# Cross-attention weighing with four heads side by side, the ones product on sums made by GpSimd, and a new order of the opening

## The diff under test

A key tile's weights of all four heads now stand together, and a step of `weigh` makes the value products of four heads in the four column groups, into one bank for the unit. The ones products move to a new step `sum_weights`: GpSimd first adds the weights of two key tiles (32 additions of 128x512 float32 over the four units), and TensorE multiplies the sums by the ones, twice a unit. The weights' buffer holds two key tiles in place of four tiles of two heads, so an exponential waits for the addition that read its place. The copies of the sums are made by two instructions a unit in place of four. The row of ones is set unit by unit, by VectorE. In the order of the transfers x comes first, and the context's stacks come later; two small activations are added that use Silu and Exp ahead of the first step that needs each. The order of all engines' steps is new throughout; a few stretches of it are shown.

```diff
+        def ready_silu():
+            act.wait_ge(s_els, 1)
+            nc.scalar.activation(table[:, 0:1], els[:, 0:1], ACT.Silu)
+        def ready_exp():
+            act.wait_ge(s_els, 1)
+            nc.scalar.activation(table[:, 1:2], els[:, 1:2], ACT.Exp)
...
-    wgt = mem.view("scores", [P, 2, LT, L])
+    wgt = mem.view("scores", [P, 2, HU, L])
+    added = [mem.view("v", [P, HU, L]), sb("added", [P, HU, L])]
...
-        pair, r = divmod(j, PAIR)
-        return 2 * pair + r % 2, r // 2
+        return j % HU, j // HU
...
-        def weigh(u, j):
-            h, lt = tile(j)
-            assert h % 2
+        def weigh(u, lt):
             if lt == 0:
-                if u == 0 and j == 1:
-                    pe.wait_ge(s_cst, 2)
+                pe.wait_ge(s_vT, u + 1)
+                after(pe, s_vc, u - 1)
+                if u == 0:
                     pe.wait_ge(before.s_z, before.z_all)
-                if j == 1:
-                    pe.wait_ge(s_vT, u + 1)
-                after(pe, s_vc, 2 * (u - 1) + h // 2 + 1)
-            pe.wait_ge(s_exp, SLOTS * u + j + 1)
-            bank = pv[h // 2]
-            for g in (h - 1, h):
-                nc.tensor.matmul(bank[g * DQ:(g + 1) * DQ, :], vT[:, u, lt, g, :], wgt[:, g % 2, lt, :],
-                                 start=(lt == 0), stop=(lt == LT - 1))
-            for g in (h - 1, h):
-                q = (g + HU // 2) % HU
-                ins = nc.tensor.matmul(bank[q * DQ:(q + 1) * DQ, :], ones32[:], wgt[:, g % 2, lt, :],
+            pe.wait_ge(s_exp, SLOTS * u + HU * (lt + 1))
+            for h in range(HU):
+                ins = nc.tensor.matmul(pv[u % 2][h * DQ:(h + 1) * DQ, :], vT[:, u, lt, h, :], wgt[:, lt % 2, h, :],
                                        start=(lt == 0), stop=(lt == LT - 1))
-            ins.then_inc(s_pv if lt == LT - 1 else s_wd, 1)
+            ins.then_inc(s_wd, 1)
+        def sum_weights(u, half):
+            if u == 0 and half == 0:
+                pe.wait_ge(s_cst, 1)
+                pe.wait_ge(before.s_ags, 2 * before.S)
+            if half == 0:
+                after(pe, s_on, u)
+            pe.wait_ge(s_add, HU * (2 * u + half + 1))
+            for h in range(HU):
+                ins = nc.tensor.matmul(total[h * DQ:(h + 1) * DQ, :], ones32[:], added[half][:, h, :],
+                                       start=(half == 0), stop=(half == 1))
+            ins.then_inc(s_sum, 1)
...
         def exponential(u, j):
             h, lt = tile(j)
-            if lt == LT - 1:
-                after(act, s_pv, 2 * u + j // PAIR)
-            elif 2 * u + j // PAIR > 0:
-                act.wait_ge(s_wd, (LT - 1) * (2 * u + j // PAIR - 1) + lt + 1)
+            after(act, s_wd, LT * u + lt - 1)
+            spent = 2 * u + lt // 2
+            if spent:
+                act.wait_ge(s_add, HU * (spent - 1) + h + 1)
             act.wait_ge(s_scT, SLOTS * u + j + 1)
-            nc.scalar.activation(wgt[:, h % 2, lt, :], scoreT[j % 2][:], ACT.Exp, scale=SCALE).then_inc(s_exp, 1)
+            nc.scalar.activation(wgt[:, lt % 2, h, :], scoreT[j % 2][:], ACT.Exp, scale=SCALE).then_inc(s_exp, 1)
...
-        def copy_sums(u, pair):
-            act.wait_ge(s_pv, 2 * u + pair + 1)
-            after(act, s_on, u)
-            after(act, s_wsp, u)
-            mine = slice(pair * HALF, (pair + 1) * HALF)
-            others = slice((1 - pair) * HALF, (2 - pair) * HALF)
-            nc.scalar.activation(val[mine, :], pv[pair][mine, :], ACT.Copy)
-            nc.scalar.activation(wsum[others, :], pv[pair][others, :], ACT.Copy).then_inc(s_vc, 1)
+        def copy_sums(u):
+            act.wait_ge(s_wd, LT * (u + 1))
+            act.wait_ge(s_sum, 2 * (u + 1))
+            after(act, s_z, u)
+            nc.scalar.activation(wsum, total[:], ACT.Copy)
+            nc.scalar.activation(val, pv[u % 2][:], ACT.Copy).then_inc(s_vc, 1)
...
+        def add_weights(u, half, h):
+            if u == 0 and half == 0 and h == 0:
+                pool.wait_ge(before.s_ags, 2 * before.S)
+            pool.wait_ge(s_exp, SLOTS * u + HU * (2 * half + 1) + h + 1)
+            after(pool, s_sum, 2 * u + half - 1)
+            nc.gpsimd.tensor_tensor(added[half][:, h, :], wgt[:, 0, h, :], wgt[:, 1, h, :], ALU.add).then_inc(s_add, 1)
...
+        def ones_row(u):
+            nc.vector.memset(stk_c[KS:KS + 1, u, :, :], 1.0).then_inc(s_ones, 1)
...
-            self_load_weights(2); self_load_ls(); self_load_x(0); self_load_weights(0); self_load_weights(6)
-            self_load_weights(1); self_load_weights(3); self_load_weights(7); self_load_scales()
-            self_load_weights(4); self_load_weights(5); cross_load_ctx(1); cross_load_ctx(0); self_load_x(1)
...
+            self_load_x(0); self_load_ls(); self_load_weights(0); self_load_weights(1); self_load_weights(2)
+            self_load_weights(4); self_load_weights(3); self_load_weights(5); self_load_weights(6)
+            self_load_weights(7); self_load_x(1); cross_load_ctx(1); self_load_scales(); cross_load_ctx(0)
...
-            cross_stack_x(0, 1); cross_stack_x(1, 1); cross_maxima_row(0); self_load_down_scales()
-            cross_stack_x(2, 0); cross_stack_x(2, 1); cross_maxima_row(1); cross_stack_x(3, 1)
-            cross_stack_x(3, 0); cross_maxima_row(2); cross_maxima_row(3); ffn_store(0); ffn_store(1)
...
+            self_move_qk(7, 1); self_move_o(5, 1); cross_stack_x(0, 0); cross_stack_x(0, 1)
+            cross_stack_x(1, 1); cross_stack_x(1, 0); cross_maxima_row(0); self_load_down_scales()
+            cross_stack_x(2, 0); cross_stack_x(3, 1); cross_stack_x(2, 1); cross_stack_x(3, 0)
+            cross_maxima_row(1); cross_maxima_row(2); cross_maxima_row(3); ffn_store(0); ffn_store(1)
...
+            cross_scores_T(0, 7); cross_scores_T(0, 8); cross_weigh(0, 1); cross_scores(1, 6)
+            cross_scores(1, 7); cross_scores_T(0, 9); cross_scores_T(0, 10); cross_scores(1, 8)
+            cross_scores_T(0, 11); cross_scores(1, 9); cross_scores(1, 10); cross_scores(1, 11)
+            cross_scores(1, 12); cross_scores_T(0, 12); cross_scores(1, 13); cross_sum_weights(0, 0)
+            cross_scores(1, 14); cross_scores(1, 15); cross_scores_T(0, 13); cross_scores_T(0, 14)
...
+            self_aggregate_rsqrt(7, 1); self_scale_gate(7, 1); self_row_rsqrt(1); cross_add_weights(0, 0, 0)
+            cross_add_weights(0, 0, 1); cross_x_low(2); cross_x_low(3); cross_add_weights(0, 0, 2)
+            cross_add_weights(0, 0, 3); cross_add_weights(0, 1, 0); cross_add_weights(0, 1, 1)
+            cross_add_weights(0, 1, 2); fw.decode(pool, 8, 3); fw.decode(pool, 9, 3)
```

More of the change, by code:

```diff
@@ L1224, in widen @@
             after(act, s_inv, u)
[L1225 to L1229, removed]
+            nc.scalar.activation(wide[:], inverse[:].unsqueeze(3).broadcast_to([P, LT, HU, DQ]),
                                  ACT.Copy).then_inc(s_wide, 1)
@@ L1238, in gpsimd @@
         pool.wait_ge(s_cst, 1)
-        nc.gpsimd.memset(stk_c[KS:KS + 1, :, :, :], 1.0).then_inc(s_cst, 1)
+        nc.gpsimd.memset(pick[:], 0.0).then_inc(s_cst, 1)
         pool.wait_ge(s_cst, 2)
[L1242 to L1248, removed]
+        nc.gpsimd.affine_select(out=pick[:], in_=pick[:], compare_op=ALU.not_equal, fill=1.0, base=0,
+                                pattern=[[-DQ, HU]], channel_multiplier=1).then_inc(s_cst, 1)
         def ctx_low(u):
@@ new lines, in _ @@
+            self_project_out(4, 0, 2); self_project_out(4, 0, 3); self_aggregate(6, 0)
+            self_project_out(4, 1, 0); self_project_out(4, 1, 1); self_project_out(4, 1, 2)
+            self_project_out(4, 1, 3); self_aggregate(6, 1); self_project_out(5, 0, 0)
+            self_project_out(5, 0, 1); self_project_out(5, 0, 2); self_project_out(5, 0, 3)
+            self_project_out(5, 1, 0); self_project_out(5, 1, 1); self_project_out(5, 1, 2)
+            self_project_out(5, 1, 3); self_scores(7, 0); self_project(7, 2, 0); self_project(7, 2, 1)
@@ new lines, in _ @@
+            self_project_out(7, 0, 1); self_project_out(7, 0, 2); cross_scores(1, 0)
+            cross_transpose_maxima(0); self_project_out(7, 0, 3); cross_scores(1, 1)
+            self_project_out(7, 1, 1); self_project_out(7, 1, 2); self_project_out(7, 1, 3)
+            cross_scores_T(0, 0); cross_scores(1, 2); cross_scores(1, 3); cross_scores_T(0, 1)
+            cross_scores_T(0, 2); cross_scores_T(0, 3); cross_scores_T(0, 4); cross_scores_T(0, 5)
+            cross_weigh(0, 0); cross_scores(1, 4); cross_scores_T(0, 6); cross_scores(1, 5)
@@ new lines, in _ @@
+            cross_scores(3, 5); cross_weigh(1, 2); cross_scores_T(1, 15); cross_scores(3, 6)
+            cross_scores(3, 7); cross_scores_T(2, 0); cross_weigh(1, 3); cross_scores_T(2, 1)
+            cross_scores_T(2, 2); cross_scores(3, 8); cross_scores(3, 9); cross_scores_T(2, 3)
+            cross_sum_weights(1, 1); cross_weigh(2, 0); cross_scores_T(2, 4); cross_scores_T(2, 5)
```

(54 more changed lines are left out.)

731 lines of the change are left out of this document (330 added, 401 removed).

## What the kernel has to compute

```python
qh = q.reshape(B, h, dq, Lq)            # h = 8, dq = 32, Lq = Lk = 512
kh = k.reshape(B, h, dq, Lk)
vh = v.reshape(B, h, dv, Lk)
qk = jnp.einsum('bhdq,bhdl->bhql', qh, kh) * scale
sm = jax.nn.softmax(qk, axis=-1)
ret = jnp.einsum('bhql,bhdl->bhdq', sm, vh)
x = _layernorm(x + gamma * ret)
```

## The kernel as it stood

| what | value |
|---|---|
| time, median of 3 runs | 404.26 us (403.05 to 409.44) |
| profiled execution | 403.88 us |
| its span on the slowest core | 402.1 us |
| TensorE busy | 367.8 us (91%) |
| VectorE busy | 316.2 us (79%) |
| ScalarE busy | 275.1 us (68%) |
| GpSimd busy | 176.7 us (44%) |
| chain that ended last, by engine | PE 69%, ACT 9%, SPq 6%, DMA 6%, DVE 5% |
| in that chain, `weigh` value products (L1150) | 3% |
| in that chain, issue of the x and context stacks (SPq L1088) | 4% |

### One profiled run, no edit

One profiled execution on the slowest core, in us unless ns is written; L12 is line 12 of the kernel. 1 busy time (PEld: TensorE's weight loads), 2 busy tenths in 40 slices (PEclk: granted clock), 3 DMA queues, 4 the chain that ended last, 5 costly groups with the idle time before them and its releaser, 6 DMA issues.

```text
span 402.1 us, 6985 instructions; the slowest of 8 cores (398.4 to 402.1 us)
## 1 busy us (share of the span) xinstructions
PE 367.8 (91%) x2272; PEld 192.4 (48%) x2272; DVE 316.2 (79%) x694; ACT 275.1 (68%) x582; POOL 176.7 (44%) x204
## 2 busy tenths in 40 slices
PE   1796999999989999999999868999999999999991
PEld 1353465455545554555554613222333547677650
DVE  4686757958988888576977988889982679999984
ACT  2588699979598764388544811677868798698731
POOL 8043434752614453426336240137300448588942
PEclk9998999999999999999999997999999999999997
DMA  7944565695955635045340110051000000000011
GB/s 192 319 149 125 162 143 140 162 218 136 205 144 141 148 108 103 0 78 100 73 89 18 29 49 2 0 185 40 1 2 0 2 0 2 2 1 2 2 52 52
DMA packets 43151, 33.98 MB, mean 84 GB/s; under 512 B 30312, under 2 KB 34792, under 8 KB 42988
## 3 DMA queue, kind: packets, MB, share of 16 engines
q1 hardware_dynamic: 43116, 33.54, 33.3%
HBM read 22.50 MB, written 1.05 MB: 59 GB/s over the span
## 4 chain that ended last, share of the span: by engine, by line
PE 69%; ACT 9%; SPq 6%; DMA 6%; DVE 5%; issue 4%; POOL 1%; POOLq 0%; ACTq 0%; DVEq 0%
PE bank L407 24%; PE bank L504 10%; PE bank L1443 9%; PE bank L1458 7%; PE bank L468 5%; SPq L1088 4%; PE bank L1150 3%; DMA r_v<-in_w_qg 3%; PE bank L452 3%; PE bank L1134 2%; PE bank L1116 2%; ACT r_scores L1205 2%; DVE c_mx L1271 2%; DMA r_ctx<-in_ctx 1%; PE bank L418 1%
## 5 line engine op out<-in xcount | busy, mean ns | idle before, releaser
L407 PE MATMUL bank<-r_w,r_x_parts 128*128 128x512 f16 x504 | 114.1, 382 | 0.5 <-DVE r_qk L693 0.5
L407 PEld LDWEIGHTS bank<-r_w,r_x_parts 128*128 128x128 f16 x504 | 49.0, 98 | 58.7 <-issue 2.9
L504 PE MATMUL bank<-r_wo,r_out_t 128*128 128x512 f16 x192 | 46.4, 383 | 0.4 <-ACT r_out_t L600 0.4
L619 POOL TENSOR_TENSOR a_rno<-a_ssq,a_neg_half 128x8 f32<-128x8 f32 x16 | 27.5, 1720 | 43.6 <-DVE a_ssq L687 43.4
L1271 DVE TENSOR_REDUCE c_mx<-bank 128x1 f32<-128x512 f32 x64 | 41.0, 683 | 7.0 <-PE bank L1116 6.9
L1205 ACT ACTIVATE r_scores<-bank 128x512 f32<-128x512 f32 x64 | 35.0, 595 | 10.1 <-PE bank L1134 9.9
L567 ACT ACTIVATE r_scores<-bank,a_a_bias,a_a_scale 128x256 f32<-128x256 f32 x64 | 30.9, 572 | 4.5 <-PE bank L452 4.3
L659 DVE SCALAR_TENSOR_TENSOR r_w<-r_stage,r_w 128x256 f16<-128x256 f32 (+1 forms) x56 | 29.6, 584 | 5.5 <-ACT r_w L528 5.5
L1150 PE MATMUL bank<-r_scores,c_vT 128*32 128x512 f32 x128 | 33.3, 603 | 0.2 <-ACT r_scores L1205 0.2
L1154 PE MATMUL bank<-r_scores,c_ones 128*32 128x512 f32 x128 | 33.3, 604 | 0.0
L638 POOL TENSOR_TENSOR a_ari<-a_ass,a_neg_half 128x4 f32<-128x4 f32 x16 | 18.7, 1170 | 33.0 <-DVE a_ass L717 33.0
(11 more groups left out here) (173 smaller groups left out, 752.2 us busy)
## 6 DMA issues: line engine op xcount, KB each, us to landing
r_stage<-in_w_qg SPq DMA_DIRECT2D x14, 384.0 KB, 4.9
r_stage<-in_w_kv SPq DMA_DIRECT2D x14, 384.0 KB, 5.2
r_stage<-in_w_o SPq DMA_DIRECT2D x16, 256.0 KB, 2.8
r_stacks<-r_ctx SPq DMA_DIRECT2D x48, 32.0 KB, 2.1
r_wo<-in_down_scales SPq DMA_DIRECT2D x1, 1408.0 KB, 6.8
xs<-in_x SPq DMA_DIRECT2D x2, 512.0 KB, 9.4
r_ctx<-in_ctx SPq DMA_DIRECT2D x4, 256.0 KB, 8.6
out<-r_stage SPq DMA_DIRECT2D x4, 256.0 KB, 2.0
```

Of the source, the lines that this page charges most:

```text
L407: ins = nc.tensor.matmul(pp[t][:], xT[a][:, kt, b * T + t * P:b * T + (t + 1) * P], w[k % 2][:, c, kt, kind * 512:(kind + 1) * 512], start ...
L504: ins = nc.tensor.matmul(y[t][:], oT[:, op, h, t * P:(t + 1) * P], wo[k % 2][:, wp, h, :], start=(begins and h == 0 and n == 0), stop=(END ...
L619: nc.gpsimd.tensor_tensor(rno[:, j, :], ssq[:, j, :], neg_half[:], ALU.pow).then_inc(s_pow, 1)
```

## Expected

The prediction took TensorE as close to the limit where the change acts, VectorE close behind. 404.3 - 6 (weighing) - 2 (opening) = 396.3 us, with 0.7 us of bubbles 397 us, range 391 to 403.

## Timing with the edit

New time over old: 1.0349, so slower.

The changed kernel takes 418.31 us (median of 4 runs, 417.39 to 439.34) against 404.35 us, a ratio of 1.0349 with a 95% interval of 1.0308 to 1.0389: it is slower by 3.5%.

A forecast was written before the change was run, and what follows sets the result against it.

The forecast's parts named there:

- 0.7 us of bubbles: Whole changed order: new waits, above all unit 1's maxima row queued behind stacks of units 2 and 3, add 0.7 us.
- The opening: Start of the kernel, TensorE busy 6.56 of 10 us from 30 to 40: earlier table loads, later context stacks save 2 us.
- The saving of TensorE: Cross-attention weighing: 24 steps for 32 remove 7.9 us of TensorE work; 6 us come through, VectorE holding back the rest.
- The bubble named: Unit 1's row of maxima waits behind all stacks of units 2 and 3; the main part of 0.7 us lost.
- The additions: GpSimd: 32 at about 1.09 us, some 35 us, none on the path; four take 4.4 us, eight exponentials 4.8 us.
- The route to a slower kernel that was named: Exponentials wait for GpSimd's additions, two-tile buffer: 2 us per half unit, eight of them, 16 us over 396.3, giving 412 us.

## Afterwards

### Why the prediction was wrong

**The main cause is the new order of the steps, and with it the row of ones moved to VectorE, not the new weighing.** Half of the loss is shown to be that. The self-attention's last projection starts at 225.8 us as the mean of the cores, 219.3 before, and no weighing is done until then. With the old order up to the first maximum of the cross-attention and the row of ones back on GpSimd, both together, it starts at 219.2 us and the kernel takes 412.1 us in place of 417.9. Most of the other half, 5.5 us, lies between the first and the last transposed scores of the cross-attention (80.1 us, 74.6 before; "the cross stretch"). Where in it the loss is seen follows the order: between unit 0's and unit 1's transposed scores lie 4.4 us before and 4.0 with the new weighing in the order of before, but 11.4 in the changed kernel and 8.7 with the old weighing in the new order. That the order alone is its cause is argued, not shown.

Four kernels have old or new weighing in the old or the new order:

| | old order | new order |
|---|---|---|
| old weighing | 404.3 us | 428.2 us (1.0559, 1.0437 to 1.0681) |
| new weighing | 447.9 us (1.1046, 1.0967 to 1.1125) | 417.9 us (1.0349), 418.2 with the row of ones on GpSimd |

The 428.2 us are with the row of ones on GpSimd, the 447.9 us with it on VectorE. Read along the top and down, the order costs some 22 us over the 406.1 us of before measured beside it, and the new weighing gives 10 back. Read the other way, the new weighing costs 43 us and the new order gives 30 back. Both mixed kernels were put together roughly, each in one way only, so neither figure is a price: the table shows that the new order loses without the new weighing, and that each needs the other.

- **The new order was priced at 0.7 us of bubbles. This is the step that failed.** The prediction took work off TensorE and kept nearly everything else in place, where the change rewrote every engine's sequence. In the cross stretch, between unit 0 and unit 1, VectorE does decoding steps and unit 2's maxima first, and TensorE and ScalarE wait for it: the gap of 4.4 us becomes 11.4, of which 2.3 us come back in front of unit 2 (3.0 to 0.7 us). On the core shown the granted clock of TensorE is 0.73 to 0.74 of full speed from 272 to 304 us, where it was 1.00 in the same part before. So TensorE is busy 1.0 us longer in this stretch with 7.9 us less to do.

- **The opening was to give back 2 us. It lost 6.5; this step failed too.** From 30 to 40 us TensorE did gain 1.55 us, but from 40 to 120 us it was busy 72.9 us in place of 77.5. Two things in the change do this, each enough alone: the new order of this stretch, and the row of ones, which VectorE now sets in four steps of 1.765 us. With the old order put back alone the last projection starts at 224.3 us, with the row put back alone at 225.5, with both at 219.2. In the first of these the chain of waits of the slowest core runs through three of the four fills, 5.3 us. The prediction did not price the row at all. Which part of the order it is stays open: with the early context stacks also put back in the queue the last projection stayed late, 227.2 us.

- **The saving of TensorE was forecast at 7.9 us, 6 of them coming through. The work went, the time did not.** A step holds the array for 1.00 us with four heads' values in it, as it did with two heads' values and ones, and there are 24 in place of 32. But no unit's transposed scores take clearly less time for it: unit 0's transposed scores take 15.6 us (15.0 before), unit 1's 16.1 (15.7), those of units 2 and 3 36.3 (36.5), the last two, on the cores shown, at full clock before and after. Only inside the new order is the new weighing seen to be worth something, the 10 us of the table. What it would give in an order that fits both stays open.

- **The bubble named, unit 1's row of maxima queued behind the stacks of units 2 and 3, did occur but wasn't the cause.** The row was ready at 276.1 and issued at 280.4 us. With the row issued ahead of unit 3's stacks, VectorE's decoding moved back and unit 1 started early, the gap fell to 4.9 us, unit 1 grew from 16.1 to 28.2 us, and the kernel took 425.2 us. A second such order took 423.4 us. Which steps of the order would have to move together stays open.

- **The additions were held to be off the path. For the time of the changed kernel that is so, though they were mis-sized.** The row that priced them at 1.09 us is a multiplication of the gate, in place, and no addition; an addition takes 1.28 us. Four are 5.1 us, more than the 4.8 us of the eight exponentials that were said just to cover them. Cut to 16 of 512 columns (0.22 to 0.26 us each) they leave the kernel at 417.6 us, no different within the uncertainty; the transposed scores of units 2 and 3 then take 34.8 us in place of 36.3, so in that stretch the additions do cost 1.5 us.

- **The route to a slower kernel that was named, exponentials waiting for additions through a buffer of two key tiles, was not what made this one slow, but it is real.** In the changed kernel ScalarE waited 2.0 us for additions, on the core shown. With the new weighing put into the order of before it waited 11.2 us for them, and the kernel took 447.9 us (1.1046), some 6 us of the loss lying ahead of the cross-attention.

With both parts of the self-attention put back, at 412.1 us, the mean span is 6.5 us over before, and 4.3 us of that lie in the cross stretch (78.9 against 74.6 us).

### What to carry to other kernels

When a change comes with a new order of steps on all engines, price the order as a term of its own, from the overlaps of the old one: here the new order with the old work in it cost 22 us where 0.7 was put down. Test it by the four corners (old and new work in old and new order), and don't read one corner as a price: the new work in the old order was slower by 10%, the old work in the new order by 6%, both new by 3.5%. Where putting back one of two suspects changes nothing, put back both before clearing either; and a chain of waits through one queue is no proof that the queue is the cause.

### What the runs showed of the hardware

A GpSimd addition slows a VectorE instruction that runs beside it. The same normalization of two rows of x took, before, in the changed kernel, and with the additions cut to 16 columns (a timeline of VectorE each):

```profile
259.26 0.99 DVE L772 TENSOR_SCALAR xs<-xs,a_mv,a_rst 128x512 f32<-128x512 f32 x2
```
```profile
261.01 2.67 DVE L781 TENSOR_SCALAR xs<-xs,a_mv,a_rst 128x512 f32<-128x512 f32 x2
```
```profile
263.21 0.99 DVE L781 TENSOR_SCALAR xs<-xs,a_mv,a_rst 128x512 f32<-128x512 f32 x2
```

In the changed kernel two additions ran from 260.72 to 263.39 us. The Trainium skill, "SBUF — State Buffer", section "Who interferes with whom", says that a tensor_scalar can enter a two-port mode and that in such a mode whichever of VectorE and GpSimd issues first holds the shared ports for its whole instruction while the other is blocked, and that tensor_reduce on trn2 never contends. The traces agree: 2.67 against 0.99 us for the first, and the maxima's reductions, which read a bank, took 683 ns on average both before and after. It cost 1.7 us here and isn't the cause of the result.

A fill of a single partition isn't cheap on VectorE: 2,048 two-byte elements in one row took 1.765 us, more than twice a maximum over 128 partitions of 512. And a stretch in which TensorE waits can cost twice: it was busy 9.57 us of the 14 from 272 to 286 us, the granted clock of that stretch is 0.74, and a ones step at 284.27 us took 1.87 us, where a full-speed one takes 1.00.
